# Channel attention on eight cores: v and attended rows moved inside SBUF, v's rest convolved on TensorE, two x sets loaded ahead

**Profiler page.** The page is one execution under the profiler, slowest core; times in us unless marked ns, Lnnn a source line. Parts: engine busy times, 40 slices in busy tenths (PEclk is TensorE's granted clock), DMA queues, the critical chain, the costliest instruction groups (busy, mean ns, idle before and its releaser), DMA issues.

```text
span 1722.9 us, 25211 instructions; the slowest of 8 cores (1703.1 to 1722.9 us)
## 1 busy us (share of the span) xinstructions
PE 1352.8 (79%) x10006; PEld 627.2 (36%) x10006; DVE 1513.1 (88%) x1187; ACT 1012.0 (59%) x2407; POOL 133.3 (8%) x145
## 2 busy tenths in 40 slices
PE   0001688999899998899989989998927998989887
PEld 0001224444344444444444444443404343433432
DVE  5777569998999999999999999996779999999990
ACT  0000547888888889788887978876723434342421
POOL 0000001001010010100101001010000011010111
PEclk9999989999999999999999999999967998989998
DMA  9999444554562563555357356444537999999998
GB/s 309 344 345 269 98 100 105 132 116 87 117 147 57 132 145 86 111 123 127 76 117 157 66 116 141 100 98 107 155 88 199 265 280 296 277 291 288 271 243 242
DMA packets 175334, 294.03 MB, mean 171 GB/s; under 512 B 10288, under 2 KB 152176, under 8 KB 166000
## 3 DMA queue, kind: packets, MB, share of 16 engines
q1 hardware_dynamic: 133024, 196.72, 40.1%
q0 software_dynamic: 26064, 70.53, 21.6%
q10 hardware_dynamic: 16128, 25.17, 4.8%
HBM read 183.32 MB, written 50.34 MB: 136 GB/s over the span
## 4 chain that ended last, share of the span: by engine, by line
PE 41%; DVE 22%; DMA 18%; ACT 12%; issue 5%; SPq 2%; POOL 0%; ACTq 0%; DVEq 0%
DVE conv_mem L1126 19%; PE psum L535 16%; PE psum L540 9%; DMA x_ring<-x_k 8%; DMA u_mem<-x_k 7%; PE psum L621 5%; PE psum L561 5%; PE psum L579 4%; ACT conv_mem L829 3%; DVE qk_mem L1043 2%; ACT qk_mem L788 2%; ACT u_mem L775 1%; ACT result L829 1%; ACT ao_main L801 1%; ACT conv_mem L813 1%
## 5 line engine op out<-in xcount | busy, mean ns | idle before, releaser
L1126 DVE SCALAR_TENSOR_TENSOR conv_mem<-u_mem,taps,conv_mem 128x2048 f32<-128x2048 f32 (+2 forms) x700 | 1047.0, 1566 | 72.4 <-DMA conv_mem<-second_mem 36.4
L535 PE MATMUL psum<-x_ring,w_main 128*128 128x512 f32 (+2 forms) x1512 | 417.6, 576 | 75.9 <-DMA x_ring<-x_k 34.1
L775 ACT ACTIVATE u_mem<-psum,u_bias 128x512 f32<-128x512 f32 (+1 forms) x412 | 246.1, 668 | 165.6 <-PE psum L540 163.5
L1126 DVE SCALAR_TENSOR_TENSOR result<-u_mem,taps,result 128x2048 f32<-128x2048 f32 (+1 forms) x140 | 248.7, 1811 | 10.4 <-DMA result<-ao_rest 6.7
L540 PE MATMUL psum<-x_ring,w_rest 64*128 64x512 f32 (+2 forms) x1512 | 239.8, 588 | 0.0
L535 PEld LDWEIGHTS psum<-x_ring,w_main 128*128 128x128 f32 (+2 forms) x1512 | 136.1, 148 | 264.9 <-issue 150.4
L829 ACT ACTIVATE conv_mem<-conv_mem 128x256 f32<-128x256 f32 x436 | 179.2, 451 | 1.0
L561 PE MATMUL psum<-u_mem,pair_diag 64*64 64x512 f32 x1536 | 172.2, 592 | 1.4 <-issue 1.4
L621 PE MATMUL psum<-qk_mem 128*32 128x192 f32 (+2 forms) x2880 | 141.1, 351 | 36.7 <-ACT ao_main L801 36.7
L1043 DVE BATCH_NORM_STATS2 qk_mem<-u_mem 128x6 f32<-128x512 f32 x192 | 116.2, 678 | 40.7 <-DMA u_mem<-x_k 40.7
L621 PEld LDWEIGHTS psum<-qk_mem 128*32 128x32 f32 x2880 | 106.9, 124 | 78.2 <-ACT ao_main L801 40.3
(11 more groups left out here) (119 smaller groups left out, 1299.8 us busy)
## 6 DMA issues: line engine op xcount, KB each, us to landing
u_mem<-x_k SPq DMA_DIRECT2D x23, 2048.0 KB, 19.6
x_ring<-x_k SPq DMA_DIRECT2D x34, 1024.0 KB, 10.0
conv_mem<-second_mem POOLq DMA_DIRECT2D x22, 1024.0 KB, 8.1
x_ring<-x_v SPq DMA_DIRECT2D x18, 1024.0 KB, 9.5
x_ring<-x_k SPq DMA_DIRECT2D x68, 256.0 KB, 10.8
v_rows<-conv_mem SPq DMA_DIRECT2D x16, 1024.0 KB, 6.1
a_rows<-conv_mem ACTq DMA_DIRECT2D x15, 768.0 KB, 9.6
conv_mem<-ao_rest POOLq DMA_DIRECT2D x22, 512.0 KB, 5.1
```

Source lines behind the costliest of these rows:

```text
L535: pe.matmul(to, w_main[:, c:c + width], x_ring[:, x_set % 2, s:s + 2 * chunks - 1:2, :], start=True, stop=False)
L775: ins = act.activation(rows, bank, ACT.Identity, bias=u_bias[:, i:i + 1])
L1126: dve.scalar_tensor_tensor(acc, u[m][:, (g + dy) % 4, :, dx:dx + W], taps[:, i, k:k + 1], before, ALU.mult, ALU.add).then_inc(taps_done[m], 1)
```

**Starting point.**

| | before |
|---|---|
| median of 3 runs (lowest, highest) | 1728.08 us (1726.9, 1728.09) |
| profiled execution | 1724.69 us |
| span of its slowest core (range of all eight) | 1722.9 us (1703.1 to 1722.9) |
| VectorE busy | 1513.1 us, 88% |
| TensorE busy | 1352.8 us, 79% |
| ScalarE busy | 1012.0 us, 59% |
| HBM read, written | 183.32 MB, 50.34 MB |
| row-pair matmuls of k_rest, stage 1 (L561) | 172.2 us busy for 1536 instructions, 16 pairs of rows |

**Computes.**

```
x = x + conv(groupnorm(x, 32 groups))          # conv stands for the following
qkv = einsum('oc,bchw->bohw', qkv_w, x)         # 1x1 convolution, 192 -> 576
qkv = depthwise 3x3 convolution of qkv, padding 1
q, k, v = split(qkv, 3)                         # 192 channels each
q, k, v = reshape(b, 8 heads, c, -1)            # in fact 24 channels times 8 chunks
q, k = l2norm(q), l2norm(k)                     # along the pixels
attn = softmax(einsum('bhcn,bhdn->bhcd', q, k) * temperature)
out = einsum('bhcd,bhdn->bhcn', attn, v)
out = einsum('oc,bchw->bohw', proj_w, out)      # 1x1 convolution, 192 -> 192
```

**Modification.** It has four parts. v_rest becomes a tile of row pairs as k_rest was: its taps go from VectorE to TensorE, for two rows in every second step. v rows and attended rows no longer pass through DRAM: one hop of DMAs inside SBUF brings them into place, 11 for v0, 10 for v_rest and 8 for an attended row. To fit 128 partitions the 192 rows of k and v are split as 128 + 64, where it was 96 + 96, and attending is done in 24 blocks of 32 output rows, each with one matmul for the 128 and one for the 64. The projection's two sets of 64-row matmuls use both halves of the array. At the start, x sets 2 and 3 go into qk_mem, idle then, once the statistics have been read, and the biases of k0 are made before those of the other tiles. The norms of k_rest are stored in ten pieces, since their order now is that of the split.

```diff
-CHUNK_HALVES, OWN_HALVES, ROW_PAIRS = "own chunks, others", "own chunks 0 and 1, 2 and 3", "32 channels of two rows"
+OWN_HALVES, ROW_PAIRS = "own chunks 0 and 1, 2 and 3", "32 channels of two rows"
 TILES = {"k0": (8, C, None), "q0": (4, 0, None), "q_rest": (2, P, OWN_HALVES), "k_rest": (8, C + P, ROW_PAIRS),
-         "v0": (8, 2 * C, None), "v_rest": (4, 2 * C + P, CHUNK_HALVES)}
+         "v0": (8, 2 * C, None), "v_rest": (8, 2 * C + P, ROW_PAIRS)}
 NAMES = list(TILES)
 SLOTS = {name: n for name, (n, _, _) in TILES.items()}
-FILLS = {"k0": 4, "q0": 2, "q_rest": 2, "k_rest": 4, "v0": 4, "v_rest": 2}
+FILLS = {"k0": 4, "q0": 2, "q_rest": 2, "k_rest": 4, "v0": 4, "v_rest": 4}
...
-USED_BY = {"k0": "v0", "q0": "v_rest"}
+USED_BY = {"k0": "v0", "k_rest": "v_rest"}
+PAIR_TILES = ["k_rest", "v_rest"]
 RING_OF = {v: k for k, v in USED_BY.items()} | {m: m for m in STAGE1}
...
-STAGE1_BANKS, STAGE2_BANKS = (0, 1, 2, 3, 7), (0, 1, 2, 3)
+STAGE1_BANKS, STAGE2_BANKS = (0, 1, 2, 3, 7), (0, 1, 2, 3, 7)
+PROJ_BANK, BIAS_BANKS, ATTENDED = 4, (5, 6), ROW_BLOCKS // 2
...
-        tiles = STAGE2 if g >= SETS1 else DVE_TILES + ["k_rest"] if g % 2 else DVE_TILES
+        whole, pairs = (["v0"], ["v_rest"]) if g >= SETS1 else (DVE_TILES, ["k_rest"])
+        tiles = whole if g % 2 == 0 else pairs + whole if g >= SETS1 else whole + pairs
...
+def rest_runs():
+
+
+    runs = []
+    for h in range(V0_HEADS, HEADS):
+        first, last = max(HC * h - P, 0), HC * (h + 1) - P
+        for half in range(2):
+            for c in range(first, last, 8):
+                at = LK - OWN * (last - first) * (2 - half) + OWN * (c - first)
+                if runs and runs[-1][:2] == (h, half) and c % QUAD and at != LA:
+                    runs[-1] = runs[-1][:4] + (runs[-1][4] + 8,)
+                else:
+                    runs.append((h, half, at, c, 8))
+    return runs
...
+        x_ahead = qk_mem[:, :].rearrange("p (q s w) -> p q s w", q=2, w=W)
+
+        def x_place(g):
+
+            return x_ahead[:, (g + 1) % 2] if g in AHEAD else x_ring[:, g % 2]
...
+        def v_part(h, at, n):
+
+            start, slot = (at, h) if at < LA else (LB * (h % 2) + at - LA, HEADS + h // 2)
+            return slice(start, start + n), slot
...
             def load_set(g):
-                if g >= 2:
-                    sp.wait_ge(u_ready, set_count(g - 2))
+                if g in AHEAD:
+                    sp.wait_ge(gn_dve, 1)
+                elif g >= 2:
+                    sp.wait_ge(u_ready, set_count(g - 4 if g - 2 in AHEAD else g - 2))
                 source, t = (x_k, g) if g < SETS1 else (x_v, g - SETS1)
-                sp.dma_start(x_ring[:, g % 2, 0:CHUNKS, :], source[0:P, :, t, :]).then_inc(x_loaded[g % 2], DMA)
+                loaded = x_ahead_loaded[g % 2] if g in AHEAD else x_loaded[g % 2]
+                sp.dma_start(x_place(g)[:, 0:CHUNKS, :], source[0:P, :, t, :]).then_inc(loaded, DMA)
                 rest = source[P:C].rearrange("c (s e) r w -> c e s r w", e=2)
                 for half in range(2):
-                    sp.dma_start(x_ring[REST * half:REST * (half + 1), g % 2, CHUNKS:, :], rest[:, half, :, t, :]).then_inc(
-                        x_loaded[g % 2], DMA)
+                    sp.dma_start(x_place(g)[REST * half:REST * (half + 1), CHUNKS:, :], rest[:, half, :, t, :]).then_inc(loaded, DMA)
 
...
-            def store_v0(r):
+            def move_v0(r):
+                to, rows = v_in[r % 2], conv["v0"][r % 2]
                 sp.wait_ge(taps_done["v0"], tap_count("v0", r, LAST))
-                sp.dma_start(v_rows[r, 0:P], conv["v0"][r % 2]).then_inc(v_stored["v0"][r % 2], DMA)
-
-            def store_v_rest(r):
-                sp.wait_ge(taps_done["v_rest"], tap_count("v_rest", r, LAST))
-                for half in range(2):
-                    sp.dma_start(v_rows[r, P:C, OWN * half:OWN * (half + 1), :], conv["v_rest"][r % 2][REST * half:REST * (half + 1)]).then_inc(
-                        v_stored["v_rest"][r % 2], DMA)
-
-            def load_v(r, part):
-
-                q, heads = r % 2, slice(0, V0_HEADS) if part == 0 else slice(V0_HEADS, HEADS)
-                sp.wait_ge(v_stored["v0"][r % 2], DMA * (r // 2 + 1))
-                if part == 1:
-                    sp.wait_ge(v_stored["v_rest"][r % 2], 2 * DMA * (r // 2 + 1))
                 if r == 0:
-                    sp.wait_ge(small_ready, small_index["pair", ROWS1 - 2, 1, 1] + 1)
+                    sp.wait_ge(taps_done["q0"], tap_count("q0", ROWS1 - 1, LAST))
                 elif r == 1:
                     sp.wait_ge(scores_done, ROWS1)
                 else:
-                    sp.wait_ge(small_ready, small_index["attended", r - 2, 3] + 1)
-                rows = v_rows[r].rearrange("c s w -> (c s) w").rearrange("(h p) w -> p h w", p=LP)
-                halves = slice(2 * heads.start, 2 * heads.stop)
-                sp.dma_start(v_in[q][:, halves, :], rows[:, halves, :]).then_inc(v_loaded[part][q], DMA)
+                    sp.wait_ge(small_ready, small_index["attended", r - 2, ATTENDED - 1] + 1)
+                for h in range(V0_HEADS + 1):
+                    for at, n in ((0, LA), (LA, LB)) if h < V0_HEADS else ((0, LB),):
+                        part, slot = v_part(h, at, n)
+                        c = HC * h + at // CHUNKS
+                        sp.dma_start(to[part, slot, :], rows[c:c + n // CHUNKS]).then_inc(v0_moved[r % 2], DMA)
+
+            def move_v_rest(r):
+                to, rows = v_in[r % 2], conv["v_rest"][0]
+                sp.wait_ge(small_evac, small_index["v_pair", r - r % 2, 1, 1] + 1)
+                for h, half, at, c, n in rest_runs():
+                    part, slot = v_part(h, at, OWN * n)
+                    group, start = c // QUAD, REST * half + QUAD * (r % 2) + c % QUAD
+                    sp.dma_start(to[part, slot, :], rows[start:start + n, OWN * group:OWN * (group + 1)]).then_inc(
+                        v_rest_moved[r % 2], DMA)
...
+                for h, half, place, c, n in rest_runs():
+                    start = LK * h + place
+                    sp.dma_start(k_norms[start:start + OWN * n].rearrange("(c e l) -> c e l", e=2, l=2),
+                                 k_rest_inv[REST * half + c % QUAD:REST * half + c % QUAD + n, :, c // QUAD]).then_inc(norms_stored, DMA)
...
-            biases(STAGE1, psum[:, 2, :]).then_inc(gn_pe, 1)
-            pe.wait_ge(bias_ready, 2)
+            biases(STAGE1[:1], psum[:, BIAS_BANKS[0], :]).then_inc(gn_pe, 1)
...
-                            pe.wait_ge(x_loaded[g % 2], 3 * DMA * (g // 2 + 1))
+                            if g in AHEAD:
+                                pe.wait_ge(x_ahead_loaded[g % 2], 3 * DMA)
+                            else:
+                                pe.wait_ge(x_loaded[g % 2], 3 * DMA * (g // 2 + 1 if g < AHEAD[0] else g // 2))
...
-            def attend(r, fills):
-                pe.wait_ge(v_loaded[0][r % 2], DMA * (r // 2 + 1))
+            def attend(r):
+
+                def block_of(n):
+                    i, quad = n // 4, n % 4
+                    rows, at = slice(BLOCK * quad, BLOCK * (quad + 1)), W * (i // ATTENDED)
+                    return small_bank(("attended", r, i % ATTENDED))[rows, at:at + W]
+
+                q, blocks = r % 2, HEADS * LQ // BLOCK
+                pe.wait_ge(v0_moved[q], V0_MOVES * DMA * (r // 2 + 1))
+                pe.wait_ge(v_rest_moved[q], V_REST_MOVES * DMA * (r // 2 + 1))
                 pe.wait_ge(small_evac, small_index["attn", 0, 3] + 1)
-                for j in fills:
-                    f = ("attended", r, j)
-                    free_small(f)
-                    for h in range(2):
-                        if 2 * j + h == V0_HEADS:
-                            pe.wait_ge(v_loaded[1][r % 2], DMA * (r // 2 + 1))
-                        for g in range(2):
-                            mm = pe.matmul(small_bank(f)[0:LQ, W * h:W * (h + 1)], attn_t[:, g, LQ * (2 * j + h):LQ * (2 * j + h + 1)],
-                                           v_in[r % 2][:, 2 * (2 * j + h) + g, :], start=g == 0, stop=g == 1)
-                    mm.then_inc(small_ready, 1)
+                for j in range(ATTENDED):
+                    free_small(("attended", r, j))
+                for n in range(blocks):
+                    pe.matmul(block_of(n), attn_t[:, 0, BLOCK * n:BLOCK * (n + 1)], v_in[q][:, n // 3, :],
+                              start=n < blocks // 2, stop=False, skip_group_check=True)
+                for n in [6 * m + a + 3 * odd for m in range(HEADS // 2) for a in range(3) for odd in range(2)]:
+                    h = n // 3
+                    part, slot = v_part(h, LA, LB)
+                    mm = pe.matmul(block_of(n), attn_t[part, 1, BLOCK * n:BLOCK * (n + 1)], v_in[q][part, slot, :],
+                                   start=False, stop=True, skip_group_check=True)
+                mm.then_inc(small_ready, ATTENDED)
...
```

(143 more changed lines are left out.)

182 lines of the change are left out of this document (84 added, 98 removed).

**After the run.** The kernel now needs 1.2% more time.

The change makes the kernel slower: 1.0121 times the time of the kernel before, with a 95% interval of 1.007 to 1.0172 (before: 1728.09 us, median of 4 runs). The forecast was 1674 us.

A forecast was written before the change was run, and what follows sets the result against it. TensorE was to replace VectorE as stage 2's limit; 1728 - 28 (rows) - 19 (start) - 13 (end) + 6 (between stages) = 1674 us, 8 in 10 between 1635 and 1705 us, faster 0.93.

The forecast's parts named there:

- VectorE sets the pace before and gives it up: Stage 2: VectorE, busy throughout a 27.7 us row, would need about 18.8 us once the v_rest taps go.
- TensorE's work stays about the same: Stage 2, per row: 25.4 us before; plus 5.4 for row pairs, less 4.4 attending and 1.0 projection, gives 25.4 us.
- The row pairs: Stage 2, TensorE: v_rest pairs add 5.4 us a row, from stage 1's 172.2 us for 16 pairs.
- attending: Stage 2, TensorE: from 16 matmuls, 8.9 us a row, to 48 narrow ones overlapping by four, about 4.5 us.
- TensorE becomes the limit: Stage 2: TensorE bounds the row with a few gaps, 25.3 to 26 us; about 2 us over 14 rows, 28 us saved.
- part of 6 us: Between the stages: SyncE's 27 transfers a row instead of 11, and k_rest's norms in ten pieces, lose 6 us.
- the way to a slower kernel: Stage 2: 29 small moves a row queued on SyncE and ScalarE arrive late; row 30 us, about 1735 us; slower 0.05.
- the DMA engines would be no limit: Stage 2: of 7.9 MB a row 5.8 MB remain, at 292 GB/s 20 us a row, not the limit.
- a gain of 19 us: Start: early load of set 2 and less later waiting save 16 us, smaller first bias batch about 3 us.
- 13 us of gain: End: last v row's 9.1 out, 8.1 back, 10.2 attending become one 8 us move and some 5 us of matmuls.

**Why the prediction was wrong.**

The forecast was 1674 us, 3% faster; the kernel became 1.2% slower, some 1749 us (1.0121 times 1728.09 us). The main cause is the time ScalarE spends issuing DMAs (putting transfers into its queue, one after the other). The change has ScalarE issue eight moves of an attended row, 10.4 and 13.4 us in two rows that follow each other, where it had issued three transfers in less than 2 us. They stand in its list ahead of the next evictions of u (the results of the 1x1 convolution), TensorE runs out of free PSUM banks, and a row comes to some 29 to 30 us where it had been 27.7 us. With nothing changed but the issuer of these eight transfers (GpSimd for ScalarE) and their place in its list the kernel took 0.986 of the time before (0.9805 to 0.9918) where the change took 1.012 (1.007 to 1.0172), and a row 26.4 us where it took 30.1 us. With the attended row through DRAM again, by four transfers that ScalarE still issues, it took 0.979, and TensorE's waits for those evictions in 280 us fell from 38.4 us to 0.4 us. SyncE's eleven v0 moves a row are a second, smaller cost: with only v0 through DRAM again, by one store and four loads, the kernel took 1.002 (0.998 to 1.005).

Point by point:

- That VectorE sets the pace before and gives it up was right. It was busy in 100% of a stage 2 window of 280 us and is in 63% after.
- That TensorE's work stays about the same was right: on core 1 it is 25.1 us a row over 8 rows, after 24.2 us over 9 rows. The forecast put both at 25.4 us, from a single row in which TensorE was busy 92% of the time; over ten rows it was 88%. The row pairs took 5.6 us a row (expected 5.4), attending 5.0 us (4.5). The Trainium skill, "TensorEngine Tiling (Array Packing)", section "Key Properties", says that small matmuls in separate tiles of the array run at the same time; the trace agrees, with 48 narrow attending matmuls (96 instructions) in 4.6 us.
- The step that failed: "TensorE becomes the limit", a row of 25.3 to 26 us. It takes the busiest engine's work for the length of a row and leaves the issuing of 29 moves out of it. SyncE's cost was entered as part of 6 us, ScalarE's not at all. The sentence on the way to a slower kernel came close in its number (a row of 30 us, 1735 us in all, slower with a chance of 0.05), and it named the queues of SyncE and ScalarE; but it has the moves themselves arrive late, where the trace has the PSUM evictions behind them late. With the eight issues off ScalarE a row is 26.4 us, and 26.1 us with v_rest's moves off SyncE too, with TensorE busy 92% on core 1. So the forecast of the row comes near once the issuing is off ScalarE, and no nearer than its upper bound.
- The issue time isn't a constant that can be multiplied by a count. On ScalarE one attended move took 0.55 us at the least and 4.3 us at most, with medians of 0.67 us for ao_main and 1.63 us for ao_rest; on GpSimd eight took 4.45 us. The Trainium skill, "DMA: Bandwidth & Descriptors", section "Issuing engines are not separate DMA queues", says that starting DMAs from several engines only saves sequencer time, "which is usually small relative to the DMA itself". For one transfer the trace agrees, with medians of 0.67 and 1.63 us of issuing against 6.6 and 8.6 us from issue to landing. But eight of them in one list come to 10.4 and 13.4 us, and taking these off ScalarE was worth 2.6% of the kernel before.
- That the DMA engines would be no limit held, but their 20 us a row was too low. The forecast divided 5.8 MB by the rate before, 292 GB/s. The bytes of the stage 2 window fell by a third (79.4 to 53.7 MB), the packets only from 61353 to 56931, and the engines are busy 87% of it at 192 GB/s, after 102% at 283 GB/s. An estimate from these shares: 25 us of a row of 29.0 us. With the attended and the v_rest moves issued by GpSimd they are at 97% from 1340 to 1560 us, and a row is 26.1 us, so there they are as near to being the limit as TensorE.
- At the start a gain of 19 us was forecast, and 13.1 us were there at the end of stage 1 on core 1 (16.4, 18.0 and 16.8 us on cores 0, 2 and 3). The first scores came 27.4 us sooner; part of the lead is lost in the stage, in which VectorE is busy some 95% of the time (190.2 of 200 us from 500 to 700 us).
- Between the stages 6 us of loss were forecast. From the last score matmul to the logits it takes 29.0 us instead of 37.5 us. The ten pieces of norms cost only 2.2 us (norms to logits 21.8 us after 19.6 us); VectorE, with fewer taps ahead of them, gets to the norms sooner.
- At the end 13 us of gain were forecast and 19.0 us of loss came: 77.6 us from the last v0 tap, after 58.6 us. (The forecast's own terms, 9.1, 8.1 and 10.2 us replaced by 8 and 5 us, give 14.4 us.) The two hops are one, but the chain of waits now runs through the last row pair (L592), which needs the sets of both rows, and then through the moves of both rows, one transfer at a time (L436 v_rest's, L428 v0's), before TensorE can attend (L718):

```profile
1649.21 14.89 PE psum L592 x96
1664.12 1.09 ACT conv_mem L877 x2
1665.23 0.57 SPq L436
...
1682.84 2.46 SPq L428
...
1692.24 0.67 SPq L436
1692.95 2.76 DMA qk_mem<-conv_mem
1695.71 0.09 issue
1695.80 4.55 PE psum L718 x48
```

  SyncE issues from 1665.2 to 1692.9 us, 27.7 us. The attended moves have a part in it: with GpSimd issuing them the end took 71.7 us, and 67.5 us with the attended row through DRAM. With v_rest's moves issued by GpSimd as well it took 72.6 us, but there the last of them stood behind other transfers in GpSimd's list. It would fit the chain that row 14 has to wait for the pair, and so for the last sets of row 15, but no run tests it: how the rest of the 19 us is split between pairing and moves stays open.

The sum, on core 1: -13.1 us in stage 1, +11.6 us to the last v0 tap, +19.0 us at the end, 17.5 us in all.

**What to carry to other kernels.**

Moving data in one hop of many small transfers instead of two hops of few large ones trades DMA traffic for time on the engine that issues them. Price every transfer on its issuer's list, at what a busy stretch of the trace shows and not at the shortest time, and look what stands behind it in that list. An engine at 33% busy (ScalarE) can still be the one that everybody waits for, as busy time leaves the issuing out, which took it another 77 of 220 us on core 1. Issue bulk moves from an engine with nothing urgent behind them, here GpSimd, and count packets as well as bytes when the DMA engines are priced.

**What the runs showed of the hardware.**

The time to issue a DMA is not fixed. In one burst of eight attended moves on ScalarE the first two took 0.56 and 0.62 us, the fifth and sixth 2.37 and 3.16 us; what stretches it was not tested. Over all rows an attended move took ScalarE from 0.55 to 4.3 us, a v0 move took SyncE from 0.57 to 3.7 us (medians 0.79 and 0.86 us), and v_rest's moves, issued between them, had medians of 0.67 us. GpSimd started the same attended moves 0.55 us apart and was the quickest issuer here; in the last row each of them stands in the trace with 1.4 to 1.9 us, but they overlap there, and the starts stay some 0.55 us apart. The Trainium skill, "DMA: Bandwidth & Descriptors", section "Issuing engine by pattern", calls sync and scalar generally faster than gpsimd; for a burst of eight moves of 128 KB inside SBUF these traces have it the other way round, 4.45 us of issuing on GpSimd against 10.4 and 13.4 us on ScalarE, and medians of 4.5 and 5.9 us to landing against 6.6 and 8.6 us.

In these traces the busy share of the DMA engines went down less than the bytes did: from before the change to after it, the bytes of a 280 us window fell by 32%, the packets by 7% and the share from 102% to 87%.
